# Softmax attention in a small language-model tower: dividing by the denominators before the output projection instead of after it

**Profile.** The page is one execution under the profiler, slowest core; times in us unless marked ns, Lnnn a source line. Parts: engine busy times, 40 slices in busy tenths (PEclk is TensorE's granted clock), DMA queues, the critical chain, the costliest instruction groups (busy, mean ns, idle before and its releaser), DMA issues. The chain is left out here.

```text
span 293.6 us, 6386 instructions
## 1 busy us (share of the span) xinstructions
PE 222.1 (76%) x2356; PEld 151.2 (51%) x2356; DVE 220.1 (75%) x466; ACT 166.5 (57%) x296; POOL 146.9 (50%) x178
## 2 busy tenths in 40 slices
PE   1878784889889998877787789778779688665830
PEld 1645353367676867755565567534445355333530
DVE  3336559331676886877889988669999987999997
ACT  2178755539876584624645355487668469444700
POOL 6993001113476553730626246689958566554630
PEclk9999998559999999979999999999999999999996
DMA  4694000000000000000000000000000000000000
GB/s 103 148 202 103 0 4 0 0 0 2 0 3 2 0 2 1 3 0 0 2 0 2 3 0 2 2 0 2 2 3 2 13 4 2 13 7 2 11 9 18
DMA packets 9324, 4.97 MB, mean 17 GB/s; under 512 B 7854, under 2 KB 8654, under 8 KB 9294
## 3 DMA queue, kind: packets, MB, share of 16 engines
q1 hardware_dynamic: 9294, 4.57, 7.2%
HBM read 4.04 MB, written 0.52 MB: 16 GB/s over the span
## 5 line engine op out<-in xcount | busy, mean ns | idle before, releaser
L390 POOL TENSOR_TENSOR shared<-shared 128x512 f16<-128x512 f32 x48 | 55.9, 1165 | 28.8 <-ACT shared L694 25.1
L1193 PE MATMUL bank<-early 64*64 64x256 f32 (+4 forms) x536 | 50.6, 347 | 10.0 <-DVE nmx L1012 2.8
L694 ACT CAST shared<-shared 128x512 f16<-128x512 f32 x48 | 29.5, 615 | 28.1 <-DVE shared L1164 27.9
L1193 PE MATMUL bank<-onehot,w3h 128*128 128x512 f16 x96 | 28.7, 381 | 18.4 <-DVE shared L1164 18.0
L1193 PEld LDWEIGHTS bank<-early 64*64 64x64 f32 (+2 forms) x536 | 28.9, 126 | 25.7 <-issue 5.7
L328 POOL TENSOR_TENSOR stat<-stat,neghalf 128x4 f32<-128x4 f32 x16 | 16.2, 1012 | 45.4 <-DVE stat L844 31.6
L1193 PE MATMUL bank<-qT,shared 128*128 128x256 f32 x112 | 34.4, 423 | 4.2 <-DVE shared L870 3.5
L1164 DVE SCALAR_TENSOR_TENSOR shared<-bank,qT 128x512 f32<-128x512 f32 x48 | 32.4, 685 | 5.0 <-ACT qT L710 3.8
L710 ACT ACTIVATE qT<-bank 128x512 f32<-128x512 f32 x48 | 28.6, 596 | 4.4 <-PE bank L1193 3.9
L423 POOL TENSOR_TENSOR oTx<-oT,oTx 128x512 f16<-128x512 f32 x16 | 18.9, 1183 | 22.2 <-ACT oTx L598 22.2
L1193 PE MATMUL bank<-onehot,w1h 128*128 128x512 f16 x96 | 28.6, 379 | 0.0
(11 more groups left out here) (215 smaller groups left out, 511.8 us busy)
## 6 DMA issues: line engine op xcount, KB each, us to landing
early<-in_tcn_w_dram SPq DMA_DIRECT2D x2, 320.0 KB, 4.3
w1s<-in_w1m_dram SPq DMA_DIRECT2D x2, 256.0 KB, 4.1
qT<-in_w3m_dram SPq DMA_DIRECT2D x2, 256.0 KB, 5.0
out_dram<-L SPq DMA_DIRECT2D x16, 32.0 KB, 1.4
idx<-in_x_dram SPq DMA_DIRECT2D x2, 255.0 KB, 4.0
qw<-in_attn_q_dram SPq DMA_DIRECT2D x2, 128.0 KB, 2.7
hTs<-in_w2m_dram SPq DMA_DIRECT2D x1, 256.0 KB
cos<-in_cos_t_dram SPq DMA_DIRECT2D x2, 96.0 KB, 2.5
```

Of the source, the lines that this page charges most:

```text
L390: nc.gpsimd.tensor_tensor(hhx[:, v % 3, 1, i, :], hh[:, u % RING, :], hhx[:, v % 3, 0, i, :], ALU.subtract).then_inc(S["lo_ready"], 1)
L694: nc.scalar.copy(hhx[:, v % 3, 0, i, :], hh[:, u % RING, :]).then_inc(S["hi_ready"], 1)
L1193: return nc.tensor.matmul(out_, l_, r_, start=a, stop=z, skip_group_check=skip)
```

**Timings so far.**

| what | value |
|---|---|
| time, median of 2 runs | 295.22 us (295.19 to 295.25) |
| profiled execution: time / span | 295.33 / 293.6 us, granted clock 0.955 |
| busy share: TensorE, VectorE, ScalarE, GpSimd | 76%, 75%, 57%, 50% |
| the eight `yT` copies of ScalarE start | 143.8 to 189.6 us |
| last `share` multiply of VectorE starts | 192.51 us |
| last residual add of `head_sum` starts | 194.35 us |
| three adds of one `head_sum` on GpSimd (median) | 0.72, 0.46, 0.45 us |

**Reference program.**

```python
h = _rmsnorm(x, ln1_w)
q = (h @ wq.T).reshape(Bx, Tx, NH, HD).transpose(0, 2, 1, 3)
k = (h @ wk.T).reshape(Bx, Tx, NKV, HD).transpose(0, 2, 1, 3)
v = (h @ wv.T).reshape(Bx, Tx, NKV, HD).transpose(0, 2, 1, 3)
...
k = jnp.repeat(k, NREP, axis=1)
v = jnp.repeat(v, NREP, axis=1)
scores = jnp.einsum('bhtd,bhsd->bhts', q, k) / jnp.sqrt(jnp.float32(HD))
causal = jnp.tril(jnp.ones((Tx, Tx), dtype=bool))
scores = jnp.where(causal[None, None], scores, jnp.float32(-1e+30))
att = jax.nn.softmax(scores, axis=-1)
y = jnp.einsum('bhts,bhsd->bhtd', att, v).transpose(0, 2, 1, 3).reshape(Bx, Tx, Cx)
x = x + y @ wo.T
flat = _rmsnorm(x, ln2_w).reshape(-1, Cx)
...
for e in range(NE):
    hh = jax.nn.silu(flat @ w1[e].T) * (flat @ w3[e].T)
    out = out + weights[:, e:e + 1] * (hh @ w2[e].T)
return x + out.reshape(Bx, Tx, Cx)
```

**Change tried.** The projection's matrix becomes 64 columns wide, with all heads stacked on its rows, so that the product sums the heads. Before it, a product with a selector matrix `dsel` (one where the row is 32n+16 and the column belongs to group n) spreads each head's denominator over the 32 rows of its group in PSUM. VectorE takes the reciprocal of that 128x256 tile in place and multiplies it with `yT` into `yN`. `yN` is projected, tile by tile, into 2 x 64 columns of the same bank, and VectorE adds the residual from PSUM into `x2`. `head_sum` on GpSimd is gone. The list of semaphore names, also changed, is left out.

```diff
--- before.py
+++ after.py
@@ -106,8 +106,8 @@
         qkvw = sb("qkvw", [P, P])
         qkvh = sb("qkvh", [P, 2, P], f16)
         lns = sb("lns", [P, 2])
-        NWO = NH * C + NH
-        wo_sb = sb("wo_sb", [P, NWO])
+        wo_sb = sb("wo_sb", [P, C])
+        dsel = sb("dsel", [P, P])
         cos4 = sb("cos4", [P, 4, 96])
         sin4 = sb("sin4", [P, 4, 96])
         hTs = sb("hTs", [P, TILES, P], f16)
@@ -120,10 +120,10 @@
         nms = ex[:, 0, :, :].rearrange("p a b -> p (a b)").bitcast(bf16).rearrange("p (x a c) -> p x a c", x=2, a=2)
         nmT = sb("nmT", [P, 2, 2, P], bf16)
         pT = qT[:, :, 0:3, :]
-        rec = sb("rec", [P, TILES, NH])
+
         yT = sb("yT", [P, 2, T])
 
-        ym = oT[:, :, :, :].rearrange("p a b c -> p (a b c)").rearrange("p (u a n c) -> p u a n c", u=2, a=2, n=NH)
+        yN = oT[:, :, :, :].rearrange("p a b c -> p (a b c)")[:, 0:2 * T].rearrange("p (u t) -> p u t", u=2)
 
         cenB = qw[:, 0:2, :].rearrange("p a (b v) -> p (a b) v", v=V)
         sqrB = sb("sqrB", [P, 4, V])
...
@@ -245,7 +245,7 @@
                 sp.dma_start(sin4[:, 2 * half:2 * half + 2, :], tt).then_inc(S["ld_ffn"], 16)
             sp.wait_ge(S["bd_zero"], 2)
             for n_ in range(NH):
-                sp.dma_start(wo_sb[32 * n_:32 * n_ + HD, C * n_:C * n_ + C],
+                sp.dma_start(wo_sb[32 * n_:32 * n_ + HD, :],
                              wo_t[HD * n_:HD * n_ + HD, :]).then_inc(S["ld_ffn"], 16)
             ov = out.rearrange("(hf p) (tt q) c -> q p hf tt c", hf=2, tt=2)
             for g in range(TILES):
@@ -283,9 +283,9 @@
             nc.gpsimd.memset(Wb[64:P, :, 0:64], 0.0).then_inc(S["wt_zero_low"], 1)
             pool.wait_ge(S["wt_zero_low"], 1)
             link(nc.gpsimd.memset(wo_sb[:, :], 0.0))
-            nc.gpsimd.affine_select(out=wo_sb[:, NH * C:NWO], in_=wo_sb[:, NH * C:NWO],
-                                    compare_op=ALU.not_equal, fill=1.0, base=-HD, pattern=[[-32, NH]],
-                                    channel_multiplier=1).then_inc(S["bd_zero"], 1)
+            link(nc.gpsimd.memset(dsel[:, :], 0.0))
+            nc.gpsimd.affine_select(out=dsel[:, :], in_=dsel[:, :], compare_op=ALU.not_equal, fill=1.0, base=-HD,
+                                    pattern=[[-32, NH], [0, 32]], channel_multiplier=1).then_inc(S["bd_zero"], 1)
             pool.wait_ge(S["bd_zero"], 2)
             link(nc.gpsimd.memset(identf[:, :], 0.0))
             link(nc.gpsimd.affine_select(out=identf[:, :], in_=identf[:, :], compare_op=ALU.not_equal, fill=1.0,
@@ -365,19 +365,10 @@
                     pool.wait_ge(S["trf_ps"], p - 1)
                 split(shl[:, p % 2, :, 1:3, :], s2[:, p % 2, :, 0, :], "fsplit_ready")
 
-            def head_sum(b):
-
-                pool.wait_ge(S["ym_ready"], 2 * b + 2)
-                m = ym[:, b % 2, :, :, :]
-                link(nc.gpsimd.tensor_tensor(m[:, :, 0:2, :], m[:, :, 0:2, :], m[:, :, 2:4, :], ALU.add))
-                link(nc.gpsimd.tensor_tensor(m[:, :, 0, :], m[:, :, 0, :], m[:, :, 1, :], ALU.add))
-                nc.gpsimd.tensor_tensor(x2[:, 2 * b:2 * b + 2, :], m[:, :, 0, :], xf[:, 2 * b:2 * b + 2, :],
-                                        ALU.add).then_inc(S["x2_ready"], 1)
-                pool.wait_ge(S["x2_ready"], b + 1)
-
             def both_rows(p):
 
                 g4 = slice(4 * p, 4 * p + 4)
+                pool.wait_ge(S["x2_ready"], 2 * p + 2)
                 nc.gpsimd.tensor_tensor(hx[:, g4, :], h[:, g4, :], x2[:, g4, :], ALU.add).then_inc(S["hx_ready"], 1)
                 pool.wait_ge(S["hx_ready"], p + 1)
 
@@ -453,7 +444,6 @@
                     third_split(RMS_ROWS[b])
                 if b in RMS_SQUARE:
                     third_root(RMS_SQUARE[b])
-                head_sum(b - 1)
                 if b % 2 == 0:
                     both_rows(b // 2 - 1)
             for u in range(PAIRS * CH):
@@ -653,7 +643,7 @@
             def y_rows(b):
                 act.wait_ge(S["y_ps"], b + 1)
                 if b >= 2:
-                    act.wait_ge(S["wo_ps"], 2 * b - 2)
+                    act.wait_ge(S["yN_ready"], b - 1)
                 nc.scalar.copy(yT[:, b % 2, :], bank[7][:, 0:T]).then_inc(S["yT_ready"], 1)
 
             def f_rows(p, b_):
@@ -1029,16 +1019,19 @@
                 V_.tensor_copy(nmT[:, b % 2, :, :].rearrange("p a b -> p (a b)"),
                                bank[0][:, 0:P].bitcast(bf16)).then_inc(S["nmT_ready"], 1)
 
-            def share(g):
-
-                b = g // 2
-                dve.wait_ge(S["wo_ps"], g + 1)
+            def shares(b):
+
+                dve.wait_ge(S["den_ps"], b + 1)
                 if b >= 2:
-                    dve.wait_ge(S["x2_ready"], b - 1)
-                link(V_.reciprocal(rec[:, g, :], bank[2][:, NH * C:NWO]))
-                V_.tensor_tensor(ym[:, b % 2, g % 2, :, :], bank[2][:, 0:NH * C].rearrange("p (n c) -> p n c", n=NH),
-                                 rec[:, g, :].unsqueeze(2).to_broadcast([P, NH, C]), ALU.mult) \
-                    .then_inc(S["ym_ready"], 1)
+                    dve.wait_ge(S["wo_ps"], b - 1)
+                link(V_.reciprocal(bank[2][:, 0:T], bank[2][:, 0:T]))
+                V_.tensor_tensor(yN[:, b % 2, :], bank[2][:, 0:T], yT[:, b % 2, :], ALU.mult).then_inc(S["yN_ready"], 1)
+
+            def rows_added(b):
+
+                dve.wait_ge(S["wo_ps"], b + 1)
+                V_.tensor_tensor(x2[:, 2 * b:2 * b + 2, :], bank[2][:, T:T + 2 * C].rearrange("p (a c) -> p a c", a=2),
+                                 xf[:, 2 * b:2 * b + 2, :], ALU.add).then_inc(S["x2_ready"], 1)
 
             def rms_square(p):
                 g4 = slice(4 * p, 4 * p + 4)
@@ -1117,7 +1110,7 @@
                 if b in (7, 8):
                     router_in(b - 7)
                 if b >= 1:
-                    share(2 * b - 2)
+                    shares(b - 1)
                 if b + 1 < B:
                     max_out(b + 1)
                 if b == 1:
@@ -1129,7 +1122,7 @@
                 if b in RMS_SQUARE:
                     rms_square(RMS_SQUARE[b])
                 if b >= 1:
-                    share(2 * b - 1)
+                    rows_added(b - 1)
                 if b == 2:
                     ln2_d(3)
 
@@ -1475,16 +1468,22 @@
                            pT[:, b % 2, 2, P * n_:P * n_ + P], False, True)
                 r.then_inc(S["y_ps"], 1)
 
-            def out_rows(b, a):
+            def denominators(b):
                 pe.wait_ge(S["yT_ready"], b + 1)
-                g = 2 * b + a
-                if g:
-                    pe.wait_ge(S["ym_ready"], g)
+                if b:
+                    pe.wait_ge(S["x2_ready"], b)
                 else:
                     pe.wait_ge(S["v_ready"], 3)
+                    pe.wait_ge(S["bd_zero"], 2)
+                mm(bank[2][:, 0:T], dsel[:, :], yT[:, b % 2, :], True, True).then_inc(S["den_ps"], 1)
+
+            def out_rows(b):
+                pe.wait_ge(S["yN_ready"], b + 1)
+                if b == 0:
                     pe.wait_ge(S["ld_ffn"], 12 * 16)
-                mm(bank[2][:, 0:NWO], yT[:, b % 2, P * a:P * a + P], wo_sb[:, :], True, True) \
-                    .then_inc(S["wo_ps"], 1)
+                for a in range(2):
+                    r = mm(bank[2][:, T + C * a:T + C * a + C], yN[:, b % 2, P * a:P * a + P], wo_sb[:, :], True, True)
+                r.then_inc(S["wo_ps"], 1)
 
             def f_transposed(p, b_):
                 pe.wait_ge(S["fsplit_ready"], p + 1)
@@ -1579,7 +1578,7 @@
                 if b < B:
                     scores_shifted(b, 0)
                 if b >= 1:
-                    out_rows(b - 1, 0)
+                    denominators(b - 1)
                 if b < B:
                     scores_shifted(b, 1)
                 if b in (6, 7):
@@ -1590,7 +1589,7 @@
                 if b < B:
                     scores_shifted(b, 2)
                 if b >= 1:
-                    out_rows(b - 1, 1)
+                    out_rows(b - 1)
                 stack_at(b, 2)
 
 
@@ -1630,7 +1629,7 @@
                         for w_, b0, read, done in ((w1h, 0, "sil_ready", "a_ps"), (w3h, 2, "hh_ready", "b_ps")):
                             if u == 0:
 
-                                pe.wait_ge(S["nmT_ready" if b0 == 0 else "ym_ready"], B if b0 == 0 else TILES)
+                                pe.wait_ge(S["nmT_ready" if b0 == 0 else "x2_ready"], B)
                                 pe.wait_ge(S["wlow_ready"], 2)
                             if u == 1:
                                 pe.wait_ge(S["rexp_in" if b0 == 0 else "max_ready"], 2 if b0 == 0 else 3 * B)
```

(2 more changed lines are left out.)

**Estimate beforehand.** VectorE was taken to set the pace in the softmax attention: 8 x 1.25 = 10 us more, less 1.5 filling waits, less 1 for unstretched work and earlier low parts, stated as about +7.3 us: 302.5 us, range 294.5 to 306.0.

**After the run.** Run time went up by 4.3%.

The changed kernel takes 308.4 us (median of 11 runs) beside 295.96 us for the kernel before (median of 10): a ratio of 1.0426, 95% interval 1.0374 to 1.0477. Three of the eleven, two at 311 us and one at 543.64 that nothing here explains, count as slow and stand outside the ratio; the other eight took 305.21 to 309.32 us. The profiled execution took 307.4 us, its span is 305.7 us and the mean granted clock 0.934 (before 295.33, 293.6 and 0.955).

What follows compares the result with a forecast made beforehand.

Steps and rivals of the forecast that it cites:

- the one on TensorE: Attention loop: TensorE swaps two products of 260 columns for one of 256 and two of 64, a few tenths less, behind VectorE.
- The reciprocal's price: VectorE, each batch: 6.3 ns per element, so 1.6 us for 256, or 1.75 us with the fixed part.
- The rival: VectorE's reciprocal: 25 ns fixed per opcode, 256 elements take 0.43 us, kernel 293.8 us; chance of within 2%: 0.38.
- VectorE's net work per batch: Attention loop: 1.75 + 0.42 + 0.29 us put on VectorE, 1.2 taken off, about 1.25 us more per batch.
- The part of the new work that would fill VectorE's present waits: Middle batches of the attention loop: 1.5 us of VectorE's added work fills its present waits and is subtracted.
- Less stretching beside GpSimd, and an earlier start of its low parts: VectorE's adds and multiplies no longer stretched beside GpSimd, and GpSimd's low parts earlier before the expert stage: 1 us less.
- The handover to the expert stage: After the last batch: no separate term for longer VectorE work beyond 8 x 1.25 us; low parts start under 1 us earlier.

**Why the prediction missed.**

The forecast was 302.5 us with a range of 294.5 to 306.0; the kernel took 308.4 us. The direction and the main cause were right. The step that failed is the one on TensorE: its part was put at a few tenths less, behind VectorE, and its clock got no term. The lower clock cost 2.5 to 3.5 us, and it takes the time out of the range.

**Main cause: the long reciprocal on VectorE.** VectorE divides 128x256 elements per batch where it had taken 128x4 twice. That one instruction takes 1761 ns. With a copy of the same shape (429 ns) in its place, and everything else of the change kept, the kernel took 294.82 us, against 296.49 for the kernel before in the same runs (ratio 0.9951); the changed kernel took 307.9 and 308.4 in two other sets. The reverse agrees: the kernel before with 1.36 us of extra reciprocal per batch took 306.88 us.

**The reciprocal's price: right.** The forecast took the 25 ns by which a 4-element reciprocal exceeds the fixed part as the elements' price, which gives 1.75 us for 256. Measured: 1.76 us, and (1761 - 1358) / 64 = 6.30 ns per element between 192 and 256 columns. The rival, that the 25 ns are fixed and 256 elements cost 0.43 us, is out. The row alone could not decide between them, and the forecast kept a chance of 0.38 for a time within 2%. The Trainium skill, "VectorE: DVE Perf Modes", "First, the fixed hardware budget", describes an iterative divide with a repeat count of 8. The traces agree in kind: an element costs about six times the 1.05 ns that it costs in a reduce.

**VectorE's net work per batch: right.** 1.25 us more was forecast; the rows of the eight batches give (14.1 + 3.4 + 2.3 - 6.8 - 2.9) / 8 = 1.26 us.

**The part of the new work that would fill VectorE's present waits, 1.5 us: wrong.** Between the first and the last `yT` copy VectorE idled 45.80 - 38.66 = 7.1 us before and 52.90 - 45.69 = 7.2 after. (The forecast's row from 158 to 164 us, with VectorE busy 5.57 of 6.00 us, is one of the fullest; over the loop it was busy 84%.) It idled 7.6 with the copy in place of the reciprocal and 7.0 in the kernel before with the extra reciprocal. Nothing came off. A likely reason, argued from the order of the work and not tested, is that TensorE in turn waits for VectorE's quotient, so that longer work on VectorE moves its waits and does not fill them.

**Less stretching beside GpSimd, and an earlier start of its low parts, together 1 us: undersized.** The rows of seven batches add 8.9 us to VectorE's busy time in the loop; it grew by 7.03. Of the 1.8 us between them 0.4 is a product of 128x256 that stands inside the window before (at 189.39 us) and behind it after (at 198.38 us). That leaves 1.4 us of relief. With three adds of the head sum's shapes put back on GpSimd the loop took 54.5 us in place of 52.9, at the full clock, with 1.6 us more of VectorE's busy time; six casts of 128x8 took 301 ns in the mean in place of 190, and a product of two 128x384 tiles in SBUF 966 in place of 559. So the relief is 1.4 to 1.6 us. The Trainium skill, "GPSIMD Engine Reference", "Specifications", says that GpSimd shares its SBUF interfaces with VectorE and contends with instructions of two SBUF inputs or in a two-port mode. The trace agrees for the product of two SBUF tiles; VectorE's product with one input in PSUM took 424 ns with the adds and without them.

**The handover to the expert stage: about right, apart from the clock.** The sum counted the last batch as one more period of 1.25 us. At the full clock the way from the last `yT` copy to the last of the four RMS squares took 8.1 us against 6.7 before, 1.4 us more. With the copy in place of the reciprocal it took 6.5, 0.2 us less than before.

**What the forecast did not have: TensorE's clock, 2.5 to 3.5 us.** TensorE gave up a little work, but it waits longer for the quotient: it was busy for 38.52 of 45.80 us of the loop before and for 39.33 of 52.90 after, and ahead of the last projection it waited 2.60 us. Behind that wait the granted clock fell to the lower level (1.2 GHz) up to about 207.5 us, and the expert products started 0.85 us apart in place of 0.43. The handover took 10.63 us in place of the 8.1 of the full clock: 2.5 us. The same shows in eight traces of seven kernels. In the four where TensorE waited 2.60 to 3.12 us ahead of the last projection, the clock fell in the handover (its mean there was 0.68 to 0.83). In the four where it waited 0.41 to 0.98 us, it stayed at 1.00. In another execution of the changed kernel the clock fell inside the loop too (0.72 from 174 to 180 and from 192 to 198 us). With products that nobody reads put into those waits the clock stayed at 1.00 from 144 to 216 us, VectorE's busy time was the same, and the kernel took 304.42 us against 307.9 unaltered, 3.5 us less. The Trainium skill, "TensorE: Matmul & The Clock Gate", "What's actually happening", says that the clock follows how busy TensorE has been of late; that agrees with these runs.

Together, in the traces of the kernel before and of the changed kernel: 7.1 us more in the loop, 1.4 in the handover at the full clock, 2.5 there for the clock, and 1.1 before the loop, which is 12.1 of spans of 293.6 and 305.7 us. At the full clock the change costs 8.5 us by these traces and 304.42 - 296.2 = 8.2 by the medians of the kernel with the waits filled. Added to 295.22 us that is 303.4 to 303.7, inside the range, which had no room for the clock. The forecast of 7.3 is near it partly by luck: its own terms, 10 less 1.5 less 1, give 7.5, and the 1.5 that did not come off was partly made up by a relief of 1.4 to 1.6 where 1 had been put.

The 1.1 us before the loop were lost early, ahead of the softmax attention: an add on GpSimd that starts at 82.1 us before starts at 83.3 after. Two of the kernels with the new structure (the copy in place of the reciprocal, and the filled waits) did not lose them (82.2 us both), so it is no fixed cost of the change; why some executions do stays open. Why the clock falls inside the loop in one execution and not in another stays open as well.

**What to carry to other kernels.**

Price a reciprocal by its columns, not as one more elementwise instruction. Dividing the narrow denominators first and spreading them afterwards, or keeping the division where the tile has one column per head, would avoid the wide one; of these only the kernel before, with one column per head, was measured. When VectorE sets the pace and gets longer, look at what TensorE does in the longer wait: if it has nothing to do there, its clock can fall, and the loss comes on top of VectorE's. The price of a shape that the kernel does not have yet can be estimated from a small one: its duration less the fixed part that a reduce of two sizes gives, divided by its elements. Such an estimate is delicate: 5 ns more or less in the fixed part would have moved the 256 columns by 0.3 us. One run at a second width settles it.

**What the runs showed that was not expected.**

Adding TensorE work made a kernel faster whose pace VectorE sets: 304.42 us with 76 spare products against 307.9 without. In the traces of that pair the lower clock had cost the loop 2.0 us and the handover 1.5, with VectorE's busy time unchanged.

The rest of the change, without the reciprocal's length, is a small gain of 0.5% (294.82 against 296.49 us). It holds one trip more between TensorE and VectorE per batch and the head sums taken off GpSimd; no run separates the two.
